# Down products of narrow passes with the relu outputs stationary, and a first turn inside the loop

## The chip, the cores and the metric

One NeuronCore of a Trainium2 chip runs the whole program. TensorE multiplies, ScalarE and VectorE convert and correct, GpSimd starts the indirect transfers, SyncE the large loads. The metric is the time of the device in microseconds for one execution.

## What is computed

The input has 2048 rows of 512 numbers. A graph layer comes first: layer norm, quantised product with a 512 x 512 weight, relu, quantisation, and a product with the 2048 x 2048 adjacency; its output is added to the input. Then a mixture of eight experts follows, of which each token uses one:

```python
probs = jax.nn.softmax(tokens @ gate_w, axis=-1)
expert_idx = jnp.argmax(probs, axis=-1)            # one of E = 8
expert_input = einsum('tec,td->ecd', sec_mask, tokens)
h = relu(einsum('ecd,edf->ecf', expert_input, w1)) # D = 512 -> F = 2048
expert_output = einsum('ecf,efd->ecd', h, w2)      # F -> D
out = einsum('tec,ecd->td', combine_weights, expert_output)
x = x + out
```

Each product runs on values split in two (hi and lo), so that one product costs three matmuls: hi x hi, hi x lo, lo x hi.

## The kernel before

The graph layer takes the first 200 us. The expert stage is a loop of passes, at least one for each expert; a pass handles up to 320 tokens of one expert (HALF), and there are eight passes here. How many tokens a pass has is known on the chip alone (tab_i), so its program is chosen by branches: WIDTHS are 256, 272, 288, 304, 320, and TensorE's code holds a chunk for each. A pass has NC = 4 chunks, and TensorE's loop has one turn per chunk: p is the pass, j (0 to 3) the chunk in it, both worked out from the turn's number qc.

A chunk has four steps. `up` of step i makes 128 rows of h from w1 and the tokens (12 matmuls, weight stationary, tokens moving, into row_acc), ScalarE takes the relu of it as h_hi, VectorE the rest as h_lo, which it tells by the semaphore hl_ready. `down` of step i adds the product with w2 to y_acc (12 matmuls: for each of four blocks k of the output, three with a block of w2 stationary and h moving), so y lies with the output's index on the partitions and tokens along the rows. The order is up 0, up 1, down 0, up 2, down 1, up 3, down 2, down 3. After the last chunk of a pass `y_copy` moves the four blocks to SBUF (two on ScalarE, two on VectorE), and in the turns j = 1, 2, 3 of the next pass TensorE turns them back with `final(c)`: four transposes for each of the three groups c of 128, 128 and 64 tokens. VectorE's `final` multiplies them by the gate's probability and adds the residual, and GpSimd scatters the rows to the output. `rows_turned(c)` transposes the gathered tokens of the next pass in the same turns. `turned_between` holds both and is run at the head of each turn.

ScalarE and VectorE also split the next weights into hi and lo, two pieces per step (lines 523 and 793), from 1 MB loads in a ring of four. The sequence on each engine is the one of the code; nothing reorders it. `wait_apart` is a wait as an instruction of its own. `widest` (lines 1365 to 1377) is the ladder of branches that picks the chunk; line 1357 is the loop itself, lines 1319, 1320, 1329 the branches of `turned_between`, line 1371 those of the ladder.

## Time and profile before

| | us |
|---|---|
| median of 3 runs (668.13 to 671.25) | 668.8 |
| the profiled execution's own time | 668.8 |
| its span | 667.2 |
| TensorE matmul busy | 598.7 |
| VectorE busy | 412.1 |
| ScalarE busy | 296.9 |
| first up product of the expert stage, start | 220.06 |
| passes 1 to 8, from first up product to first up product (the eighth to the transposes at the end) | 53.00, 51.72, 53.79, 51.63, 55.47, 53.81, 51.80, 59.27 |

The page gives busy time by engine and by group. A matmul's busy time is longer than the distance to the next one, since they are pipelined; the starts in the timeline give the distance. "Issue" is time in which an engine waited for nothing that the profile shows. PEldq are the instructions of TensorE's sequencer: branches, register operations, separate waits.

### The profile page before, as it was taken

The page shows a single profiled execution, that of the slowest core. Times are in us where ns is not written, and L with a number is a line of the kernel's source. Part 1 is how long each engine was busy: PE and PEld are TensorE (multiplying, and loading weights), DVE is VectorE, ACT ScalarE, POOL GpSimd, SP SyncE. Part 2 cuts the span into 40 slices and gives each one's busy share as a digit, 9 for nine tenths or more (in the row PEclk, how much of TensorE's full clock was granted, in tenths as well). Part 3 has the DMA queues.
Part 4 walks back from the last instruction along what each step waited for, and adds up shares of the span by engine and source line. Part 5 has one row for each costly group of instructions (what it writes and reads, how often), then busy time and mean ns, then how long its engine had stood idle before and what let it go on. Part 6 is the DMA issues. An engine that isn't in the chain of part 4 may idle for free.

```text
span 667.2 us, 13600 instructions
## 1 busy us (share of the span) xinstructions
PE 598.7 (90%) x4240; PEld 556.4 (83%) x4241; DVE 412.1 (62%) x866; ACT 296.9 (44%) x577; POOL 136.8 (21%) x186
## 2 busy tenths in 40 slices
PE   1799999999972899999999999999999999999991
PEld 1578778888861899999999999999999999999980
DVE  7997685666864456666665666666556666665631
ACT  1788353333211345545444544544445454544420
POOL 3100121111014402001600610520331150060041
PEclk9999989999995899999999999999999999999996
DMA  8504484554112434533653465455453464364011
GB/s 322 247 1 190 152 321 174 189 187 177 62 64 60 157 126 172 229 151 138 241 210 140 172 231 200 155 178 204 191 181 157 167 252 172 142 235 177 26 36 36
DMA packets 21399, 110.45 MB, mean 166 GB/s; under 512 B 5101, under 2 KB 5117, under 8 KB 10752
## 3 DMA queue, kind: packets, MB, share of 16 engines
q1 hardware_dynamic: 12816, 89.15, 35.1%
q0 software_dynamic: 8560, 21.01, 9.0%
q8 instruction: 12, 0.20, 0.1%
q14 instruction: 11, 0.09, 0.0%
HBM read 100.30 MB, written 13.64 MB: 171 GB/s over the span
## 4 chain that ended last, share of the span: by engine, by line
PE 84%; DVE 6%; issue 5%; ACT 2%; DMA 1%; POOL 0%; SPq 0%; DVEq 0%; POOLq 0%; ACTq 0%
PE row_acc L1279 30%; PE y_acc L1290 29%; PE row_acc L1143 13%; PE y_acc L1090 2%; PE y_acc L1137 2%; PE tp L1269 2%; PE tp L1261 2%; PE row_acc L1080 2%; ACT hi L466 1%; DMA x<-x_rows 1%; DVE bn L679 1%; PE tp L1127 1%; DVE lo L625 1%; PE tp L1101 1%; DMA fb<-xn_rows,slot_idx 1%
## 5 line engine op out<-in xcount | busy, mean ns | idle before, releaser
L1279 PE MATMUL row_acc<-S,hi 128*128 x1024 | 200.5, 292 | 21.3 <-issue 21.3
L1290 PE MATMUL y_acc<-fr,hi 128*128 128x256 f32 (+3 forms) x1024 | 196.4, 288 | 0.0
L1279 PEld LDWEIGHTS row_acc<-S,hi 128*128 128x128 f32 x1024 | 162.4, 191 | 28.7 <-issue 28.7
L793 DVE TENSOR_TENSOR lo<-raw,hi 128x512 fp32r<-128x512 f32 x256 | 165.4, 688 | 2.6
L1290 PEld LDWEIGHTS y_acc<-fr,hi 128*128 128x128 f32 x1024 | 161.0, 190 | 0.0
L1279 PE MATMUL row_acc<-S,lo 128*128 x512 | 147.7, 288 | 0.0
L1290 PE MATMUL y_acc<-fr,lo 128*128 128x256 f32 (+3 forms) x512 | 147.2, 287 | 0.0
L523 ACT ACTIVATE hi<-raw 128x512 fp32r<-128x512 f32 x256 | 146.3, 622 | 0.0
L1046 DVE SCALAR_TENSOR_TENSOR fr<-row_acc,fr 128x320 fp32r<-128x320 f32 x128 | 62.7, 490 | 128.9 <-ACT fr L602 128.9
L602 ACT ACTIVATE fr<-row_acc 128x320 fp32r<-128x320 f32 x128 | 56.0, 438 | 165.7 <-PE row_acc L1279 165.0
L1279 PEld LDWEIGHTS row_acc<-S,lo 128*128 128x128 f32 x512 | 97.8, 191 | 0.0
L1290 PEld LDWEIGHTS y_acc<-fr,lo 128*128 128x128 f32 x512 | 97.2, 190 | 0.0
L1143 PE MATMUL row_acc<-S,hi 128*128 128x512 f32 x208 | 85.1, 409 | 0.0
L1143 PE MATMUL row_acc<-S,lo 128*128 128x512 f32 x208 | 82.2, 395 | 0.0
L431 POOL DMA_INDIRECT out_rows<-fb,idx_s x24 | 23.7, 987 | 258.8 <-DVE fb L1006 258.2
L625 DVE SCALAR_TENSOR_TENSOR lo<-raw,con,hi 128x512 fp32r<-128x512 f32 x64 | 44.6, 744 | 6.4 <-ACT hi L466 6.2
L1143 PEld LDWEIGHTS row_acc<-S,hi 128*128 128x128 f32 x208 | 39.7, 191 | 7.8
L1143 PEld LDWEIGHTS row_acc<-S,lo 128*128 128x128 f32 x208 | 39.7, 191 | 7.7
L466 ACT ACTIVATE hi<-raw,con 128x512 fp32r<-128x512 f32 x64 | 42.0, 711 | 5.6 <-PE y_acc L1090 5.5
L570 ACT ACTIVATE S<-tp 128x512 f32 (+3 forms) x27 | 14.2, 526 | 63.1 <-PE tp L1261 63.1
L993 DVE TENSOR_TENSOR S<-tp,S 128x512 f32 (+3 forms) x27 | 16.3, 603 | 30.7 <-ACT S L570 30.7
L385 POOL DMA_DIRECT2D out_rows<-fb x16 | 8.9, 557 | 124.6 <-DVE fb L777 67.7
(194 smaller groups left out, 538.2 us busy)
## 6 DMA issues: line engine op xcount, KB each, us to landing
raw<-experts SPq DMA_DIRECT2D x64, 1024.0 KB, 6.2
raw<-adj_tiles SPq DMA_DIRECT2D x16, 1024.0 KB, 5.3
out_rows<-fb POOLq DMA_DIRECT2D x16, 256.0 KB, 2.4
xn_rows<-x POOLq DMA_DIRECT2D x16, 256.0 KB, 2.3
x<-x_rows SPq DMA_DIRECT2D x3, 1024.0 KB, 10.3
fb<-gnn_weight SPq DMA_DIRECT2D x2, 512.0 KB, 4.7
x<-x_rows SPq DMA_DIRECT2D x2, 512.0 KB, 6.7
fb<-xn_rows,idx_g POOLq DMA_INDIRECT x24, 6.1
```

The source lines that it names most:

```text
L431: nc.gpsimd.indirect_dma_start(out=out[:, :], out_offset=bass.IndirectOffsetOnAxis(ap=idx_s[0:n, c:c + 1], axis=0), in_=xres[0:n, c, :], i ...
L466: nc.scalar.activation(piece(hi, slot, j), piece(raw, slot, j), ACT.Copy if scale is None else ACT.Identity, scale=1.0 if scale is None el ...
L523: nc.scalar.activation(piece(hi, slot, j), piece(raw, item % RING, j), ACT.Copy).then_inc(hi_ready, 1)
L570: nc.scalar.activation(dst, tp[(c + 1) % 2][:, 0:KD * n].rearrange("p (k n) -> p k n", k=KD), ACT.Copy) \
L602: nc.scalar.activation(h_hi[:, s % 2, :], row_acc[s % 2][:, 0:HALF], ACT.Relu) \
L625: v.scalar_tensor_tensor(out=piece(lo, slot, j), in0=a, scalar=scale, in1=b, op0=ALU.mult, op1=ALU.subtract).then_inc(lo_ready, 1)
L793: v.tensor_tensor(piece(lo, slot, j), piece(raw, item % RING, j), piece(hi, slot, j).bitcast(F32), ALU.subtract).then_inc(lo_ready, 1)
L993: v.tensor_tensor(x_lo, tp[(c + 1) % 2][:, 0:KD * n].rearrange("p (k n) -> p k n", k=KD), x_hi.bitcast(F32), ALU.subtract).then_inc(xt_lo, 1)
L1046: v.scalar_tensor_tensor(out=h_lo[:, s % 2, :], in0=row_acc[s % 2][:, 0:HALF], scalar=0.0, in1=h_hi[:, s % 2, :].bitcast(F32), op0=ALU.max ...
L1143: last = mm(row_acc[j % 2][:], part[:, j, jt * P:(jt + 1) * P], S[:, jt, :], start=(jt == 0 and part is hi), stop=(jt == NT - 1 and part i ...
L1279: last = mm(row_acc[i % 2][:, 0:w], a[:, 0, at:at + P], b(k, w), start=(k == 0 and m == 0), stop=(k == KD - 1 and m == 2))
L1290: last = mm(y_acc[k][:, 0:w], a[:, 1, at:at + P], b[:, i % 2, 0:w], start=False, stop=False, skip_group_check=True)
```

## The change

Four things are changed together.

First, passes of at most 256 tokens. Their `down` step takes h as the stationary operand (two blocks of 128 tokens) and w2 as the moving one, 512 columns: six matmuls, into y_acc[0] and y_acc[1], with tokens on the partitions. `y_copy` then takes one block of 512 on each of ScalarE and VectorE, and no `final` transposes are needed: TensorE only adds to fin_full, VectorE's `final` reads y_rows. Whether the pass before was narrow is a branch in each place (`turned_or_rows` on TensorE, If_lt on ScalarE and VectorE, which load the pass's number of tokens in step 13).

Second, TensorE's loop. It keeps chunk_no, pass_no and part_no in registers, which `count_chunk` sets ahead of the last down step, in place of a division at the turn's head.

Third, waits. `up` no longer waits for hl_ready, and `down` waits for lo_ready in its last step alone.

Fourth, the ladder and the first turn. The chunk of 256 columns stands first, behind one compare; the other widths stand in the Else branch behind a second compare, and the ladder `narrowest` leads to them. The gathering and transposing of the first pass's tokens (`first_rows`) is no longer ahead of the loop. It is the loop's first turn, taken because the token registers start at 2T, and its code stands behind all chunks.

```diff
+            def turned_or_rows(count, c):
+                with pe.If_lt(count, WIDTHS[0] + 1):
+                    pe.sem_inc(fin_full[c], 1)
+                with pe.Else():
+                    final(c)
+                pe.nop()
...
             def up(q, i, w, x_hi, x_lo):
                 pe.wait_ge(lo_ready, SPLIT_0 + 2 * FC * q + 2 * i + 1)
-                pe.wait_ge(hl_ready, FC * q + i + 1)
...
+            def down_rows(q, i):
+                if i == FC - 1:
+                    pe.wait_ge(lo_ready, SPLIT_0 + 2 * FC * q + 2 * i + 2)
+                pe.wait_ge(hl_ready, FC * q + i + 3)
+                at = i * STEP
+                for c in range(2):
+                    for a, b in ((h_hi, hi), (h_hi, lo), (h_lo, hi)):
+                        last = mm(y_acc[c][:], a[:, i % 2, c * P:(c + 1) * P], b[:, 1, at:at + D],
+                                  start=False, stop=False, skip_group_check=True)
+                last.then_inc(y_done, 1)
...
+                count_chunk(q)
                 down(q, 3, w)
...
                     with pe.Else():
+                        p = pe.snap(pass_no)
                         wait_apart(pe, fin_ready[2], p + 1, pe_tick)
-                        final(0)
+                        turned_or_rows(tokens_before, 0)
...
+            with pe.Fori(0, n_turns):
+                turned_between()
                 n_tok = pe.snap(tokens)
+                with pe.If(n_tok <= WIDTHS[0]):
+                    chunk(WIDTHS[0])
+                with pe.Else():
+                    with pe.If(n_tok <= T):
+                        narrowest(n_tok, 1, len(WIDTHS) - 1)
                     with pe.Else():
-                        widest(a, mid - 1)
+                        first_rows()
                     pe.nop()
```

On ScalarE and VectorE:

```diff
             def y_copy(p):
-                dve.wait_ge(y_done, NF * p)
-                for k in range(2, KD):
-                    v.tensor_copy(yT[:, k, :], y_acc[k][:, 0:HALF]).then_inc(yt_vec, 1)
+                wait_apart(dve, y_done, NF * p, vec_tick)
+                with dve.If_lt(pass_tokens, WIDTHS[0] + 1):
+                    v.tensor_copy(y_rows[:, 1, :], y_acc[1][:]).then_inc(yt_vec, 2)
+                with dve.Else():
+                    for k in range(2, KD):
+                        v.tensor_copy(yT[:, k, :], y_acc[k][:, 0:HALF]).then_inc(yt_vec, 1)
...
+                    if s == NF - 3:
+                        dve.reg_load(pass_tokens, tab_i[0:1, 2, bass.ds(p, 1)])
```

How TensorE's instructions stand at the head of a turn, in `turned_between` up to the turn j = 2. Before (L1269 is a transpose of `final`, L1261 one of `rows_turned`):

```order
L1319 COMPARE_AND_BRANCH
L1320 COMPARE_AND_BRANCH
L1320 UNCONDITIONAL_BRANCH
L72 ISA
L1269 MATMUL tp<-ident,fb 128x128 x4
L72 ISA
L1261 MATMUL tp<-ident,fb 128x128 x4
L1322 UNCONDITIONAL_BRANCH
L1319 UNCONDITIONAL_BRANCH
L1329 COMPARE_AND_BRANCH
```

and after (L1305 and L1297 are these transposes; L1287 is the branch of `turned_or_rows`):

```order
L1395 COMPARE_AND_BRANCH
L1396 COMPARE_AND_BRANCH
L1397 ISA
L1396 UNCONDITIONAL_BRANCH
L1400 ISA
L1287 COMPARE_AND_BRANCH
L1287 UNCONDITIONAL_BRANCH
L1305 MATMUL tp<-ident,fb 128x128 x4
L1289 UNCONDITIONAL_BRANCH
L72 ISA
L1297 MATMUL tp<-ident,fb 128x128 x4
L1399 UNCONDITIONAL_BRANCH
```

A branch and its jump have come in ahead of the transposes of `final`.

The end of a chunk on TensorE. Before, the end of the chunk of 272 columns and the start of that of 256, which stood last:

```order
L1290 MATMUL y_acc<-fr,hi 128x272 x2
L1290 MATMUL y_acc<-fr,lo 128x272
L1371 UNCONDITIONAL_BRANCH
L1306 ISA
L1274 ISA
L1275 ISA
L1279 ISA
```

and after, the last down step of the chunk of 256 columns with the ladder that now stands behind it:

```order
L1369 ISA
L1324 REGISTER_ALU
L1328 MATMUL y_acc<-hi,fr 128x512
L1328 MATMUL y_acc<-lo,fr 128x512
L1328 MATMUL y_acc<-hi,fr 128x512 x2
L1328 MATMUL y_acc<-lo,fr 128x512
L1328 MATMUL y_acc<-hi,fr 128x512
L1460 UNCONDITIONAL_BRANCH
L1463 COMPARE_AND_BRANCH
L1443 COMPARE_AND_BRANCH x2
L1375 ISA
L1312 ISA
```

The down step is half as many matmuls of 512 columns, the narrow chunk is left by a jump of its own, and a wide chunk lies behind up to four compares.

The end of the loop on TensorE, after the change, behind the last wide chunk; before, the rows L1345 to L1354 that answer to these stood ahead of the loop:

```order
L1445 UNCONDITIONAL_BRANCH x2
L1463 UNCONDITIONAL_BRANCH
L1425 TENSOR_LOAD tab_i
L1426 TENSOR_LOAD tab_i
L1426 ISA x2
L1427 ISA
L1297 MATMUL tp<-ident,fb 128x128 x8
L1297 MATMUL tp<-ident,fb 128x64 x4
L1435 MATMUL tp<-ident,small 16x128
L1465 UNCONDITIONAL_BRANCH
L1462 UNCONDITIONAL_BRANCH
```

The first rows have moved from the loop's front to behind all chunks, and the jumps out of the nested branches stand ahead of them.

## Rows read from the trace of the kernel before

**Rows 1.** The page, part 1: busy us (share of the span) and instructions.

```profile
PE 598.7 (90%) x4240; PEld 556.4 (83%) x4241; DVE 412.1 (62%) x866; ACT 296.9 (44%) x577; POOL 136.8 (21%) x186
```

**Rows 2.** Windows by pass, two of eight: length, busy by engine, clock, DMA.

```profile
273.06:324.78 51.72, 50.05 (x412) 48.91 (x413) 32.53 (x57) 25.67 (x54) 8.51 (x9) 1.00 0.47 181
324.78:378.57 53.79, 52.11 (x412) 50.92 (x413) 32.94 (x57) 26.17 (x54) 13.91 (x15) 1.00 0.49 184
```

**Rows 3.** Groups by shape; timeline (start, us) of 256 and of 512 columns.

```profile
L1290 PE MATMUL y_acc<-fr,hi 128*128 128x256 f32 x512 | 94.5, 284 | 0.0
...
L1290 PE MATMUL y_acc<-fr,lo 128*128 128x256 f32 x256 | 72.4, 283 | 0.0
...
322.58 0.40 PE L1290 MATMUL y_acc<-fr,hi 128*128 128x256 f32 x2
...
323.90 0.28 PE L1290 MATMUL y_acc<-fr,lo 128*128 128x256 f32 x1
...
139.77 0.39 PE L1143 MATMUL row_acc<-S,lo 128*128 128x512 f32 x1
...
141.84 0.39 PE L1143 MATMUL row_acc<-S,hi 128*128 128x512 f32 x1
```

**Rows 4.** Chain of 268 to 290 us (start, us, what); TensorE's waits (total, times, longest).

```profile
272.32 0.74 issue
...
285.04 0.44 PE tp L1269 x4
...
285.91 0.43 issue
...
PE row_acc L1279 <- issue: 21.3, 31, 9.6
```

**Rows 5.** Sequencer by line, 231.4 to 234.5 us: ns min/median/max, first to last start.

```profile
L1319 PEldq COMPARE_BRANCH  x1: 83/83/83, 232.1 to 232.1; - x1
...
L1320 PEldq COMPARE_BRANCH  x1: 203/203/203, 232.2 to 232.2; - x1
...
L1319 PEldq COMPARE_BRANCH  x1: 169/169/169, 233.1 to 233.1; - x1
...
L1360 PEldq MOVE  x1: 29/29/29, 233.3 to 233.3; - x1
...
L1371 PEldq COMPARE_BRANCH  x2: 202/205/208, 233.4 to 233.7; - x2
```

**Rows 6.** VectorE's last h_lo of a chunk and the sequencer's step behind it.

```profile
L1046 DVE SCALAR_TENSOR_TENSOR fr<-row_acc,fr x1: 491/491/491, 231.0 to 231.0; 128x320 fp32r<-128x320 f32 x1
...
L1357 PEldq FUSED_REGOPS  x1: 42/42/42, 231.6 to 231.6; - x1
...
L1046 DVE SCALAR_TENSOR_TENSOR fr<-row_acc,fr x1: 492/492/492, 602.2 to 602.2; 128x320 fp32r<-128x320 f32 x1
...
L1371 PEldq COMPARE_BRANCH  x2: 163/166/169, 602.8 to 603.0; - x2
```

**Rows 7.** First turn: sequencer, timeline, chain, and instruction packets of 211:214 and 216:219.

```profile
L1345 PEldq TENSOR_LOAD <-tab_i x1: 312/312/312, 205.6 to 205.6; - x1
...
206.67 1.97 PE L1261 MATMUL tp<-ident,fb 128*128 128x128 f32 x8 [5.69 <-DMA fb<-xn_rows,slot_idx]
...
210.83 9.23 issue
...
L1371 PEldq COMPARE_BRANCH  x2: 2959/3908/4857, 211.6 to 216.5; - x2
...
q8 instruction: 2, 0.03, 8.2%
...
q8 instruction: 1, 0.02, 1.9%
...
q8 instruction: 12, 0.20, 0.1%
```

**Rows 8.** Timeline of the end: the transposes behind the last pass.

```profile
650.55 1.09 PE L1269 MATMUL tp<-ident,fb 128*128 128x128 f32 x8 [1.17 <-DVE fb L999]
```

More of the change, by code:

```diff
@@ L573, in y_copy @@
             def y_copy(p):
-                act.wait_ge(y_done, NF * p)
-                for k in range(2):
-                    nc.scalar.activation(yT[:, k, :], y_acc[k][:, 0:HALF], ACT.Copy).then_inc(yt_act, 1)
+                wait_apart(act, y_done, NF * p, act_tick)
+                with act.If_lt(pass_tokens, WIDTHS[0] + 1):
+                    nc.scalar.activation(y_rows[:, 0, :], y_acc[0][:], ACT.Copy).then_inc(yt_act, 2)
+                with act.Else():
+                    for k in range(2):
+                        nc.scalar.activation(yT[:, k, :], y_acc[k][:, 0:HALF], ACT.Copy).then_inc(yt_act, 1)
             def split_after_hi(p, s):
@@ L1352, in _, with first_rows @@
-            pe.wait_ge(prob_ready, 1)
-            pe.wait_ge(xt_lo, 2)
-            nc.tensor.transpose(prob_ps, prob, ident[:]).then_inc(prob_done, 1)
-            tokens = pe.alloc_register("tokens")
-            pe.reg_mov(tokens, HALF)
-            with pe.Fori(0, n_pass * NC) as qc:
-                p, j = qc // NC, qc % NC
-                turned_between(p, j)
-                n_tok = pe.snap(tokens)
-                def x_part(part):
-                    return lambda k, w: xT[:, bass.ds(p % 2, 1), part, k, 0:w].rearrange("p a n -> p (a n)")
-                def widest(a, b):
-                    if a == b:
-                        chunk(p, j, qc, WIDTHS[a], x_part(0), x_part(1))
-                        return
-                    mid = (a + b + 1) // 2
-                    with pe.If(n_tok > WIDTHS[mid - 1]):
-                        widest(mid, b)
+            def first_rows():
+                pe.wait_ge(tab_ready, 1)
+                pe.reg_load(tokens_next, tab_i[0:1, 2, 0:1])
+                n_pass = pe.value_load(tab_i[0:1, 3, 0:1], min_val=E, max_val=E + MAX_OVER)
+                pe.reg_mov(n_turns, n_pass * NC + 1)
+                for c in range(NSEG):
+                    pe.wait_ge(gathered[c], 16)
+                    if c == 2:
+                        pe.wait_ge(xt_lo, 1)
+                    rows_turned(c)
+                pe.wait_ge(prob_ready, 1)
+                pe.wait_ge(xt_lo, 2)
+                nc.tensor.transpose(prob_ps, prob, ident[:]).then_inc(prob_done, 1)
@@ new lines, in narrowest @@
+            def narrowest(n_tok, a, b):
+                if a == b:
+                    chunk(WIDTHS[a])
+                    return
+                mid = (a + b - 1) // 2
+                with pe.If(n_tok <= WIDTHS[mid]):
+                    narrowest(n_tok, a, mid)
+                with pe.Else():
+                    narrowest(n_tok, mid + 1, b)
+                pe.nop()
+            pe.reg_mov(tokens, 2 * T)
+            pe.reg_mov(tokens_before, 2 * T)
+            pe.reg_mov(tokens_next, 2 * T)
@@ L1375, in widest @@
                     pe.nop()
-                widest(0, len(WIDTHS) - 1)
+            n_pass = pe.snap(pass_no)
             pe.wait_ge(yt_act, 2 * n_pass + 2)
```

89 lines of the change are left out of this document (62 added, 27 removed).

## The prediction

> **What bounds the kernel now.** I read the page first: TensorE is busy 90% of the span [rows 1], and of its matmuls the two halves of the expert stage, line 1279 (up) and line 1290 (down), are by far the largest groups. The table by pass shows the stage as eight stretches of 52 to 59 us (the second and third stand in [rows 2]), with TensorE busy 97% of each at the upper level of its clock. The groups by shape say how wide they are: 512 + 256 matmuls of 256 columns are 64 down steps of 12, so four passes of 16 steps are narrow [rows 3]; by the order of the timeline they are the 1st, 2nd, 4th and 7th. The other four run 272 (3rd and 6th), 288 (5th) and 304 columns (8th).
>
> Then the chain around the end of a turn: between the last down product and the first up product of the next turn lies "issue", 0.74 us without transposes, 0.43 us behind eight of them [rows 4]. The list of waits has it 31 times, 21.3 us in all, of which 9.6 are the very first up product [rows 4]. So there are two limits: in a turn TensorE's matmuls, between turns its sequencer. What the sequencer does there stands in [rows 5]: a jump at 233.1 and the next instruction at 233.3; a taken branch at 233.4, the next at 233.7; a compare at 232.1 that falls through (83 ns) and the next at 232.2. I price a **jump at 0.23, a taken branch at 0.27, a compare that falls through at 0.14, a register operation or a semaphore at 0.10 us**.
>
> What starts this string of small steps? Not a full queue. In a narrow pass VectorE writes the last h_lo from 231.0 for 491 ns, and the first step follows at 231.6; in the 304 pass it is 602.2 plus 492 ns, then a jump at 602.8 [rows 6]. It is 0.10 to 0.13 us each time, whatever the width (31 turns; the narrow and the widest stand there). The sequencer is held by the wait of the last down step for hl_ready, and then has the whole string before it. The time from the end of the last up product to the next turn is therefore: relu on ScalarE and VectorE, plus string. Matmuls in between are covered.
>
> **The change, part by part.** The profiled execution is the median one (668.8 us for a span of 667.2), so I add to 668.8.
>
> *Down products.* A narrow step takes 12 matmuls of 256 columns now, 6 of 512 after. The first stand 0.120 us apart (322.58 to 323.90 are 11 intervals), matmuls of 512 columns in the adjacency stage 0.230 (139.77 to 141.84 are 9) [rows 3]. A step falls from 1.44 to 1.38 us, which looks like 64 x 0.06 = 4 us. But the third and fourth step of a turn lie behind the last up product, in the time that relu and string set, so only 32 steps count: **-2.0 us** (-4 if all did, 0 if the larger products start less tightly).
>
> *Transposes of finished rows.* Where the pass before was narrow, 12 of them go, 48 in all. At 0.11 us each (8 in 0.88 us [rows 4]) that is 5.2 us of TensorE time, but in a turn whose length is set by the string they are cover, not length. I take 0 for the matmuls and count what stands in their place: a compare that falls through, a semaphore, a jump (0.47), less some 0.05 for issuing four transposes: +0.42 per turn with j = 1 to 3. Where they stay, one taken branch more: +0.27. In turns j = 2, 3 a register move comes too, +0.09.
>
> *The ladder of widths.* The order of instructions shows the same everywhere: one register operation less at the head of a turn (-0.13) and one less in the first up product (-0.10). Then the way to the right chunk and, at its end, out of the nested branches:
> 256: two taken branches become one fall-through, and one jump is new at the end: -0.40 + 0.23 = -0.17.
> 272: taken + through becomes taken + three through (+0.28), and one jump becomes three (+0.46): +0.74.
> 288: +0.41 and one jump more: +0.64. 304: +0.27, two jumps stay two: +0.27.
> With the -0.23 of every turn: -0.40, +0.51, +0.41, +0.04.
>
> *Sum over turns* (three turns j = 1 to 3 of each pass). 1st, 4th, 7th pass (256, transposes stay): 3 x (-0.40 + 0.27) + 0.18 = -0.21 each. 2nd (256, gone): +0.24. 3rd (272, gone): 3 x 0.93 + 0.18 = 2.97. 5th (288, gone): 2.67. 6th (272, stay): 2.52. 8th (304, gone): 1.56. Together +9.3. The seven turns j = 0 mix the way out of one width with the way into the next: ways in 3 x -0.40 + 2 x 0.28 + 0.41 + 0.27 = 0.04, ways out 4 x 0.23 + 2 x 0.46 + 0.23 = 2.07, and -0.19 each for the rest, +0.8. **The string grows by 10.1 us**, and nothing covers it, since "issue" is already above zero in each transition. Nearly all of it falls on wide passes, which the new form of the products does not help. Its bounds: 7 if each step costs two thirds, 12 if gone transposes save no issue time.
>
> *First turn.* The first up product comes at 220.06, 9.6 us after TensorE's last transpose [rows 4]; its data were there 9.23 us earlier, at 210.83 [rows 7]. Two branches at line 1371 take 4.857 and 2.959 us, while two instruction packets of 16 KB start beside the first and one beside the second [rows 7]: that is code not yet loaded. Queue q8 has 12 packets in the whole run [rows 7] and none after 225 us, so each piece is fetched once and the loop then stays loaded. After the change, the far branch (past all chunks to the gathering of first rows) is taken while TensorE waits for the gather, 5.69 us idle before 206.67 [rows 7]. From the last small matmul, 5.7 us and 0.4 before 206.67 (200.6), eight register moves (0.7), a jump, the head of the turn and its branches (1.3) bring it to 202.8. Without a miss the first up product would follow the last transpose by 1.9 us, at 212.0: 8.0 us to gain at most. The far branch now passes four pieces of code instead of two and one; from 4.86 for two and 2.96 for one I get 6.5 (packets asked for 0.7 us apart) to 8.7 us (1.9 each), so it ends at 209.3 to 211.5. Then come the two register loads of line 1425, which take 1.0 us today (205.6 to the transposes at 206.67 [rows 7]), so these start 3.6 to 5.8 us later. The gain is 8.0 less that: 4.4 to 2.2, and 8 if only the target is fetched. I take **-4.5 us**. TensorE's slow start behind the gap is the same before and after, and moves with it.
>
> The Trainium skill, "Runtime: NRT & Kernel Launch", section "Instruction fetch mechanics", says that a taken branch out of the loaded window fetches the target page alone. By that rule the far branch would cost one fetch and the sum would be that of rival B. The Trainium skill, "Advanced Engine Details and Errata", section "Control Flow Timing", gives a jump 51 ns and a compare-and-branch 108 ns; by these prices, as an estimate, the string would grow by some 3 us instead of 10. This trace shows 169 to 223 ns for taken ones and again 60 ns to the next instruction, so the trace's prices stand in the sum.
>
> *Tail.* The last pass is wide. y_copy gets a semaphore step and a taken branch (0.3), TensorE a taken branch ahead of the 8 transposes at 650.55 [rows 8] (0.27), VectorE's final one more (0.1): **+0.7 us**. ScalarE and VectorE also read a register per pass in step 13 (0.4 us); VectorE has 1 us of idle per step (62% busy [rows 1]), which covers it; without that cover it would be 3 us. Their narrow copies (one of 512 for two of 320) are shorter and off the path.
>
> **Sum:** 668.8 - 2.0 + 10.1 - 4.5 + 0.7 = 673.1 us.
>
> **The rivals.**
> A. The sequencer is not tied to hl_ready but to the number of instructions queued. Then wider products put it twice as far ahead in time, and in narrow passes the "issue" vanishes. Twelve transitions at about 0.5 and four at 0.8 give -9.5, all 64 steps count (-2 more), 12 transposes (-1.3), and 0 for the narrow string (it held +0.4): about 660 us. For it: the leads elsewhere in a turn. Against it: [rows 6], the same 0.1 us behind VectorE at three widths. It decides if the first step comes before the last h_lo is written. This one ends on the faster side.
> B. One fetch per far branch: the miss of 2.96 us [rows 7], begun at 202.8, ends at 205.8, hidden under the gather; the first product comes near 212, 3.5 us better than my sum, 669.6. For it: one packet for the second branch. Against it: two for the first, whose target also lay outside.
> C. The nested jumps are folded into one. Then 272 loses 0.46 and 288 0.23 per turn, 8 turns and 4: 4.6 us less, 668.5. Against it: 602.8 and 603.0, two jumps in a row today [rows 6].
> D. Fetches four times 1.9 us, and a new stall in the later relu chain because narrow down steps give VectorE 0.06 us less cover: 2.3 and 1 us more, 676.5.
>
> **How the numbers follow.** Forecast 0.48, A 0.13, B 0.15, C 0.09, D 0.15. A measurement tells 0.5%, 3.3 us, from no change: faster is below 665.5, slower above 672.1. Faster is A and a rest, 0.16. Slower is D and two thirds or more of the forecast, 0.50; between them B, C and the forecast's lower end, 0.34. The range leaves out A and goes to 664.5 below (B and C together, and all 64 steps) and 677.5 above.
>
> **What would show it.** "Issue" before the first up product: 0.9 to 1.4 us in 272 and 288 passes, about as now in narrow ones. Passes of 256 columns shorter by 0.4 us at most besides their first turn, 272 and 288 ones longer by about 3. First up product at 215.6. The first step between turns still 0.1 us behind the last h_lo. If narrow passes fall by over 2 us each, A holds and the forecast is wrong; if wide passes keep their lengths, the price of the ladder is.

## The result and the profile after

The changed kernel takes 680.18 us (median of 4 runs, 677.91 to 680.48) against 668.48 us of the kernel before in the same comparison: 1.0171 times as long, 95% interval 1.0147 to 1.0194, so 11.7 us slower. The forecast was 673.1, its range 664.5 to 677.5: slower was the likelier side, but the time lies 7.1 us above the forecast and 2.7 above the range.

The page of the changed kernel, part 1 (against [rows 1]) and the instruction queue of part 3:

```profile
PE 596.8 (88%) x3808; PEld 533.8 (79%) x3809; DVE 409.0 (60%) x859; ACT 296.0 (44%) x574; POOL 138.7 (20%) x186
...
q8 instruction: 14, 0.23, 0.2%
```

TensorE's busy time is nearly the same and the span is 11 us longer, so most of the time lies between matmuls. The queue that fetches code (q8) has 14 packets where it had 12 [rows 7].

Windows by pass (length, busy of TensorE, its weight loads, VectorE, ScalarE, GpSimd, granted clock, DMA share, GB/s); the 1st, 3rd, 4th, 7th and 8th pass:

```profile
212.50:265.24 52.74, 51.98 (x317) 45.90 (x317) 30.15 (x52) 25.31 (x52) 12.28 (x15) 0.94 0.52 188
316.76:382.17 65.41, 55.43 (x401) 53.83 (x401) 31.82 (x54) 25.66 (x53) 15.27 (x17) 0.92 0.40 152
382.17:433.10 50.93, 49.52 (x317) 43.30 (x317) 33.08 (x57) 25.96 (x53) 11.11 (x12) 1.00 0.53 196
...
598.54:662.00 63.46, 57.84 (x405) 56.31 (x406) 29.00 (x50) 23.37 (x48) 15.03 (x16) 0.97 0.22 84
```

The 4th pass (256 columns) went from 51.63 to 50.93. The 3rd (272) went from 53.79 [rows 2] to 65.41: 11.6 us in one pass, of which the forecast had some 3. Its clock is no longer 1.00 either.

**The first turn**, two rows of TensorE's timeline (start, us, what, idle before):

```profile
207.02 1.97 PE L1297 MATMUL tp<-ident,fb 128*128 128x128 f32 x8 [7.24 <-issue]
...
212.49 0.79 PE L1316 MATMUL row_acc<-S,hi 128*128 x2 [1.64 <-issue]
```

And the branch of the sequencer that leads to the first rows (count, duration in ns as min/median/max, first and last start):

```profile
L1463 PEldq COMPARE_BRANCH  x1: 4290/4290/4290, 201.4 to 201.4; - x1
```

The first up product comes at 212.49 instead of 220.06, where 215.6 was forecast. Two things make up these 7.57 us. The first rows wait for a small table, tab_i, which VectorE writes. In this execution it was written 1.2 us earlier than in the one before the change; that belongs to the stage ahead, which no edit touches. The write before, the write after, and TensorE's first register load after:

```profile
L979 DVE CAST tab_i<-tab x1: 196/196/196, 205.3 to 205.3; 128x64 int32<-128x64 f32 x1
...
L988 DVE CAST tab_i<-tab x1: 194/194/194, 204.1 to 204.1; 128x64 int32<-128x64 f32 x1
...
L1425 PEldq TENSOR_LOAD <-tab_i x1: 324/324/324, 205.8 to 205.8; - x1
```

The far branch takes 4.29 us and ends at 205.74. The table was there at 204.3, so most of the branch is hidden and its last 1.4 us are not: the register load starts as the branch ends, and the idle time before the transposes ends with "issue" where it ended with a DMA [rows 7]. From the table to the transposes it is 2.73 us, where it was 1.16. From the last transpose to the first up product it is 2.01 us, where it was 9.92. So the change itself gains 7.9 - 1.6 = 6.3 us, and the earlier stage gives 1.2 more.

**The third pass.** The sequencer's branches at line 1443, where the first chunk of 272 columns ends:

```profile
L1443 PEldq COMPARE_BRANCH  x2: 287/2477/4667, 327.3 to 327.7; - x2
```

TensorE's timeline around them:

```profile
328.89 0.29 PE L1344 MATMUL y_acc<-fr,lo 128*128 128x272 f32 x1
334.44 1.09 PE L1297 MATMUL tp<-ident,fb 128*128 128x128 f32 x4 [5.26 <-issue]
335.93 0.82 PE L1316 MATMUL row_acc<-S,hi 128*128 x2 [0.40 <-issue]
```

Two jumps lead out of the 272 chunk. The first (287 ns) passes over the 288 chunk; the second, over the chunks of 304 and 320 to the end of the ladder, takes 4667 ns. The code queue (packets, MB, share) in the window 327:334, and at 319:320, beside the turn before it, the first of this width:

```profile
q8 instruction: 3, 0.05, 4.3%
...
q8 instruction: 1, 0.02, 7.1%
```

The transition between those two turns takes 7.04 us from the last down to the first up product, where it took 1.44 before.

**The granted clock.** Three stretches of the changed kernel that have no counterpart before:

```profile
334.40:341.20 6.80, 6.36 (x27) 6.00 (x28) 2.34 (x4) 2.07 (x4) 0.00 (x0) 0.50 0.00 0
368.50:371.90 3.40, 3.40 (x17) 3.40 (x17) 1.42 (x3) 1.47 (x3) 0.55 (x2) 0.50 0.01 0
645.00:648.40 3.40, 3.40 (x16) 3.40 (x15) 0.16 (x1) 0.63 (x2) 1.11 (x2) 0.50 0.01 0
```

0.50 is the lower of the two levels, 1.2 GHz. The turns with these stretches are longer than the same turns before by 2.36, 1.53 and 1.56 us.

The first turn begins at the lower level in both kernels. After the change 5.8 us of it lie there, before it 3.0 (the line of the kernel after comes first):

```profile
212.49:218.30 5.81, 5.81 (x29) 5.72 (x30) 1.78 (x3) 1.76 (x4) 2.89 (x5) 0.50 0.34 88
...
220.06:223.10 3.04, 3.04 (x14) 3.04 (x15) 0.00 (x0) 0.08 (x1) 2.43 (x3) 0.51 0.50 117
```

**Everything together**, from the starts of the first and last products of all 32 turns in both traces: first up product 7.57 earlier; 31 transitions 16.62 longer; the turns themselves 1.25 longer (15 narrow ones shorter by 0.30 to 0.39 each, together 5.0; three dips of the clock 5.45; the first turn 0.88 longer); tail 0.8. 668.8 - 7.57 + 16.62 + 1.25 + 0.8 = 679.9, and the profiled execution's own time is 680.1.

A turn is measured here from the start of its first to the start of its last product, a transition from there to the next first product. To compare with the forecast another cut is better, since the string of steps hangs on the last up product and two down steps lie behind it. From the first to the last up product, the 16 narrow turns are 0.12 us shorter each, 1.9 in sum, when the first turn's low clock is left aside (1.2 us). From a turn's last up product to the next turn's first, the 31 stretches are 13.2 us longer, 4.67 of them in the far jump. **That leaves 8.6 us for the string.** The other 0.21 us by which a narrow turn is shorter only go over into the transition behind it: the last two down steps are shorter, and the last product, being longer, starts earlier before its end.

### The profile page after: what moved, and what is told of

Read it like the earlier page. It is cut to its first block, busy times and chain, and to the rows that moved or that the text cites. A ratio compares the mean times of both kernels' runs of the same rounds, so it can differ in the third digit from the quotient of the medians.

```text
span 678.3 us, 12725 instructions
## 1 busy us (share of the span) xinstructions
PE 596.8 (88%) x3808; PEld 533.8 (79%) x3809; DVE 409.0 (60%) x859; ACT 296.0 (44%) x574; POOL 138.7 (20%) x186
## 4 chain that ended last, share of the span: by engine, by line
PE 80%; DVE 7%; issue 6%; ACT 3%; DMA 2%; POOL 0%; SPq 0%; DVEq 0%; ACTq 0%; POOLq 0%
PE row_acc L1316 31%; PE y_acc L1344 15%; PE y_acc L1328 13%; PE row_acc L1171 11%; PE tp L1297 2%; PE y_acc L1118 2%; PE y_acc L1165 2%; ACT hi L468 1%; PE tp L1305 1%; DVE bn L688 1%; PE row_acc L1108 1%; DMA x<-x_rows 1%; PE tp L1155 1%; DMA fb<-xn_rows,slot_idx 1%; DVE lo L634 1%
## 5 line engine op out<-in xcount | busy, mean ns | idle before, releaser
L1316 PE MATMUL row_acc<-S,hi 128*128 x1024 | 205.9, 298 | 20.5 <-issue 15.3
L1316 PEld LDWEIGHTS row_acc<-S,hi 128*128 128x128 f32 x1024 | 169.6, 196 | 31.1 <-issue 28.4
L1344 PE MATMUL y_acc<-fr,hi 128*128 128x272 f32 (+2 forms) x512 | 101.8, 293 | 0.0
L1316 PEld LDWEIGHTS row_acc<-S,lo 128*128 128x128 f32 x512 | 100.5, 196 | 0.0
L1328 PE MATMUL y_acc<-hi,fr 128*128 128x512 f32 x256 | 88.2, 395 | 0.0
L1344 PEld LDWEIGHTS y_acc<-fr,hi 128*128 128x128 f32 x512 | 81.3, 188 | 0.0
L1344 PE MATMUL y_acc<-fr,lo 128*128 128x272 f32 (+2 forms) x256 | 74.8, 292 | 0.0
L1328 PEld LDWEIGHTS y_acc<-hi,fr 128*128 128x128 f32 x256 | 48.3, 189 | 10.0
L1328 PE MATMUL y_acc<-lo,fr 128*128 128x512 f32 x128 | 50.5, 395 | 0.0
L1344 PEld LDWEIGHTS y_acc<-fr,lo 128*128 128x128 f32 x256 | 48.1, 188 | 0.0
L1171 PEld LDWEIGHTS row_acc<-S,hi 128*128 128x128 f32 x208 | 39.1, 188 | 7.5
```

The lines of the kernel that those rows point to most:

```text
L1171: last = mm(row_acc[j % 2][:], part[:, j, jt * P:(jt + 1) * P], S[:, jt, :], start=(jt == 0 and part is hi), stop=(jt == NT - 1 and part i ...
L1316: last = mm(row_acc[i % 2][:, 0:w], a[:, 0, at:at + P], b(k, w), start=(k == 0 and m == 0), stop=(k == KD - 1 and m == 2))
L1328: last = mm(y_acc[c][:], a[:, i % 2, c * P:(c + 1) * P], b[:, 1, at:at + D], start=False, stop=False, skip_group_check=True)
L1344: last = mm(y_acc[k][:, 0:w], a[:, 1, at:at + P], b[:, i % 2, 0:w], start=False, stop=False, skip_group_check=True)
```

## Experiments

Numbers in brackets are the ratio to the kernel before, with its 95% interval. "In turn" and "transition" are the two kinds of length above.

**1. First rows ahead of the loop.** In the changed kernel:

```diff
+            first_rows()
             with pe.Fori(0, n_turns):
...
                     with pe.Else():
-                        first_rows()
+                        pe.nop()
```

> The changed kernel with the gathering of the first rows placed ahead of the loop again, so that the first turn goes straight into the narrow chunk next to the loop's head. Theory M (a piece of TensorE's code that a jump passes over is not loaded and is fetched when it is first needed, 3 to 5 us each time): the first up product comes at about 212, as in the changed kernel, but the jump at the end of the first chunk over all wide chunks is now the far one and costs 4 to 5 us in the open near 224; the miss of 4.67 us in the third pass may go or stay. About 680, 676 to 685. Theory N (only the far branch to the first rows upset the loading, the order of the chunks is harmless): no step of over 2 us anywhere, 4.7 us off, about 675.5.

683.05 us (1.0223, 1.0182 to 1.0265). The first product came at 209.97, and then two jumps failed to find their code, at the end of the first chunk and at the end of the first 272 chunk:

```profile
L1461 PEldq COMPARE_BRANCH  x1: 4212/4212/4212, 222.0 to 222.0; - x1
...
L1443 PEldq COMPARE_BRANCH  x2: 295/2670/5046, 329.6 to 330.0; - x2
```

Theory N falls. The branch over all chunks to the first rows isn't what makes the later miss; the order of the chunks is enough, with the narrow one at the near end and the loop's end at the far one.

The second jump shows that theory M isn't the whole of it either. It leads to one more jump, at line 1464:

```profile
L1464 PEldq COMPARE_BRANCH  x1: 189/189/189, 335.1 to 335.1; - x1
```

From there it is on to the loop's end at line 1458, and in this kernel only no-operations stand between the two. All eight narrow turns before had run through that loop's end, the first of them behind its own miss at 222.0. So, unless a boundary between two pieces falls within these few instructions, code that had been loaded was fetched again: it wasn't missing because it had been passed over. This run also has five dips of the clock behind its start, two of them behind the misses, two behind gaps of 1.75 and 1.87 us, and one behind two gaps of 1.11 and 1.03 us.

**2. The old form of the down products in the changed kernel**, with its copies, additions and transposes:

```diff
-                if w == WIDTHS[0]:
-                    down_rows(q, i)
-                    return
...
-                        turned_or_rows(tokens_before, 0)
+                        final(0)
```

> The changed kernel with the narrow down products, their copies and their additions in the old form (12 products of 256 columns, transposes of finished rows in every pass); loop, ladder of widths and first turn stay as changed. My theory (the choice between rows and transposes costs more in the string of steps between turns than the wider products save): products +5.0, choice 12 turns x 0.42 + 12 x 0.27 + 16 x 0.09 = -9.7, tail -0.7, in all 5.4 less than the changed kernel, 674.8. Rival (the choice is hidden, only the products count): 4 to 5 us more, 684 to 685. The miss in the third pass should stay near 4.7 us.

668.86 us (1.0010, 0.9988 to 1.0032): 11.3 less than the changed kernel, not 5.4. The miss stays (5.19 us), but there is one dip of the clock, behind it, where the changed kernel had three. So the row form costs the changed kernel more than its own steps; two of the dips, some 3 us, go with it.

**3. The row form alone in the kernel before**, the same functions put in.

> The kernel before with only the new form of the narrow down products (rows out, with its choice of copies, transposes and additions); its loop, waits, ladder of widths and first turn stay as they were. My theory: -5.0 for the products, +9.7 for the choice, +0.7 at the tail: 5.4 more than before, about 673.9. Rival (the choice is hidden): 4 to 5 us less than before, 664. No miss behind the first turn, and the first up product at 220 as before.

677.27 us (1.0142, 1.0098 to 1.0186), 9.2 more. No miss, no dip. Narrow turns are 0.31 to 0.39 shorter, transitions 12.24 longer in sum. The expectation counted the products in another way than the prediction: of the 0.33 per narrow turn, 0.12 are gained and 0.21 go over into the transition behind it. Cut at the last up product, the traces have -2.1 in products, +8.9 in string and +0.8 at the tail, 7.6 in all, and 1.6 more because the first turn ran longer at the low clock. The prediction's own terms for it were -2.0, +9.7, +0.7 = +8.4.

**4. What the string is tied to.** The kernel before:

```diff
-                    nc.scalar.activation(h_hi[:, s % 2, :], row_acc[s % 2][:, 0:HALF], ACT.Relu) \
+                    nc.scalar.activation(h_hi[:, s % 2, 0:256], row_acc[s % 2][:, 0:256], ACT.Relu) \
...
-                    v.scalar_tensor_tensor(out=h_lo[:, s % 2, :], in0=row_acc[s % 2][:, 0:HALF], scalar=0.0,
+                    v.scalar_tensor_tensor(out=h_lo[:, s % 2, 0:256], in0=row_acc[s % 2][:, 0:256], scalar=0.0,
```

> The kernel before with relu and its remainder over 256 of the 320 columns (columns 256 and up of h keep other values, so wide passes compute less than they should). The width of no matmul changes. Theory S (the sequencer stands at the wait for the last h_lo and has the string of steps still before it): the string starts earlier by what the two operations shrink, at most a fifth of 491 ns on VectorE and as much on ScalarE, 0.1 to 0.17 us in 31 turns: 3 to 5 us less. Theory Q (the sequencer is held by the number of queued instructions): no change, within 1 us.

663.32 us (0.9942, 0.9921 to 0.9964), 4.7 less than the before of its comparison. The groups of the two operations (busy, mean ns) in the kernel before:

```profile
L602 ACT ACTIVATE fr<-row_acc 128x320 fp32r<-128x320 f32 x128 | 56.0, 438 | 165.7 <-PE row_acc L1279 165.0
...
L1046 DVE SCALAR_TENSOR_TENSOR fr<-row_acc,fr 128x320 fp32r<-128x320 f32 x128 | 62.7, 490 | 128.9 <-ACT fr L602 128.9
```

and in this one:

```profile
L604 ACT ACTIVATE fr<-row_acc 128x256 fp32r<-128x256 f32 x128 | 49.2, 385 | 165.2 <-PE row_acc L1283 164.3
...
L1050 DVE SCALAR_TENSOR_TENSOR fr<-row_acc,fr 128x256 fp32r<-128x256 f32 x128 | 54.2, 423 | 123.7 <-ACT fr L604 123.7
```

Together they are 53 + 67 = 120 ns shorter, and all 31 transitions are shorter, 14 of them by 0.13 us, the others by 0.06 to 0.27: 4.1 in sum. The widths of the matmuls are the same, and no turn became shorter by more than 0.13 us. The sequencer stands at the wait for the last h_lo, as the prediction held; its rival A falls.

**5. The price of a step.** In the kernel before, at the head of each turn, once and twice:

```diff
             with pe.Fori(0, n_pass * NC) as qc:
                 p, j = qc // NC, qc % NC
+                with pe.If_lt(tokens, 4 * T):
+                    pe.reg_mov(spare, 0)
+                with pe.Else():
+                    pe.nop()
+                pe.nop()
```

> The kernel before with one compare that falls through, one register move and one jump more at the head of every turn. My price of them (0.14 + 0.10 + 0.23 = 0.47 us, nothing covers it): 31 turns x 0.47 = 14.6 us more, about 683, and every transition longer by 0.47. Rival (51 and 108 ns for jump and compare, the figures of the Trainium skill, Advanced Engine Details and Errata, section Control Flow Timing, and as much again for the move: 0.21 to 0.26): 6.5 to 8 us more, 675 to 677. If the steps were covered by queued matmuls: no change.

> The same with two such groups per turn. By price alone 2 x 14.6 = 29 us more than before, 698, each transition 0.94 longer (up to 2.5 us between the turns). Theory D (TensorE's granted clock falls in some turns that follow a gap of over 2.1 us; in the changed kernel and its variants it did so after 1 of 3 such gaps, and after none shorter): this run has dips of the clock behind transitions of 2.3 to 2.5 us, each 1.5 us in its turn, in all 5 to 20 us beyond the price: 703 to 715; the run with one group has none, since its transitions stay near 2.0. Rival (the dips belong to the code misses or to the wide passes' own work): no dips in either, 698.

683.23 us (1.0225, 1.0195 to 1.0254) and 696.28 us (1.0428, 1.0404 to 1.0453): 15.7 and 28.7 more. In the chain of waits of the first of them the transition that read 0.74 [rows 4] reads:

```profile
276.30 1.17 issue
```

One group costs 0.43 us per transition, 13.2 in sum, and two cost 0.81, 25.2 in sum; the rest of the 15.7 and 28.7 us lies mostly ahead of and in the first turn. The price read off single starts in [rows 5] (0.47) is a tenth too high for one group and a seventh for two. The Trainium skill, "Advanced Engine Details and Errata", section "Control Flow Timing", gives 51 ns for a jump and 108 ns for a compare-and-branch. With a register move priced like one of them, that makes 6.5 to 8 us as an estimate; the transitions of this run grew by 13.2, so the measurement disagrees.

The doubled string had no dip at all, though 24 of its transitions take 2.09 to 2.41 us. One window of that run, from its first turn's up products to its end:

```profile
222.00:675.00 453.00, 419.70 (x3291) 406.77 (x3290) 255.46 (x438) 203.85 (x417) 98.58 (x103) 1.00 0.44 163
```

So theory D falls in the form in which it was put: a long transition isn't enough. Most of these transitions are broken up by transposes, and the longest stretch from one matmul's start to the next is 1.90 us.

**6. A straight ladder.** In the changed kernel, in place of the branching one:

```diff
+            def ladder(n_tok, a):
+
+                if a == len(WIDTHS):
+                    first_rows()
+                    return
+                with pe.If(n_tok <= (WIDTHS[a] if a < len(WIDTHS) - 1 else T)):
+                    chunk(WIDTHS[a])
+                with pe.Else():
+                    ladder(n_tok, a + 1)
```

> The changed kernel with one straight ladder (256, 272, 288, 304, 320, first rows) in place of the branching one; every compare that is not met leads to the next, so that the first turn walks through all pieces of the loop's code in order, and a chunk ends in a single jump. Theory M (pieces that a jump passes over are missing later): no step of over 1 us behind the first turn, so the 4.67 us of the third pass go; the walk costs more in the first turn, five steps of 0.7 to 2 us from 202.8 on, first up product between 212 and 219. String: 272 0.7, 288 0.4 a turn less than changed. In all about 680 - 4.7 - 4.5 + 0 to 6: 671 to 677, 673 the likeliest. Theory N (the third pass misses for another reason): a step of 4 to 5 us stays, 677 to 681.

671.45 us (1.0042, 1.0022 to 1.0062), 8.7 less than the changed kernel. The miss of the third pass is gone, and so are all dips of the clock. The string is shorter too: beside the miss, the transitions have 7.3 us less in sum. The price is the walk through the code in the first turn, by the sequencer's branches there:

```profile
L1442 PEldq COMPARE_BRANCH  x5: 234/3079/3339, 202.3 to 212.0; - x5
```

Four of the five take 2.85 to 3.34 us, where 0.7 to 2 were expected; the first product comes at 222.13, 9.6 us later than in the changed kernel. The page has twelve packets of code again, as before:

```profile
q8 instruction: 12, 0.20, 0.1%
```

**7. The same ladder with the old down products.**

> The same straight ladder and first turn in the loop, with the narrow down products in the old form. From the run with the old form alone (668.9, 11.3 less than changed, with its miss of 5.6 us in the third pass): 668.9 - 5.6 - 4 (string of 272 and 288) + 0 to 6 for the walk: 659 to 665, 661 the likeliest. If the miss stays, 665 to 670.

662.38 us (0.9910, 0.9885 to 0.9935). No miss behind the first turn, 12 packets. It is 9.1 less than with the row form. That is what the row form as a whole loses, choice and products together, in a third loop and without dips.

**8. Two forms of the light loop.** The loop that counts in registers and waits twice less per step, with the ladder and the order of chunks of before; in one the first rows stand beside the narrow chunk (`with pe.If(n_tok < 0): first_rows()`), in the other ahead of the loop.

> The loop that counts in registers and has two waits less per step, with the ladder of before (widest chunks first, narrow one last), old form of the down products, and the gathering of the first rows beside the narrow chunk, as the last choice of that ladder. The first turn takes the same two far branches as before (4.86 and 2.96 us), now beside the gather: first up product at 215 to 217, no later miss. String: 0.23 less per turn everywhere, 0.27 more in narrow turns. 668.5 - 7.1 + 4.3 - 4: about 661.5, 658 to 665. If the far jump alone made the later miss (theory N), a step of 4 to 5 us appears in the third pass here too.

> The kernel before with only its loop made light (chunk, pass and part counted in registers, two waits less per step); ladder, down products and first rows ahead of the loop as they were. -0.23 us in each of 31 turns: about 661.4 (660 to 663). The two far branches of the first turn stay in the open, first up product at 219 to 220. If the waits and register steps were hidden, no change: 668.

663.77 us (0.9933, 0.9905 to 0.9962) and 660.56 us (0.9881, 0.9859 to 0.9903). Neither misses again behind the first turn, though both pass over chunks in it: passing over code isn't enough for a later miss. In the second, transitions are 6.5 us shorter in sum, 0.16 to 0.27 in most. In the first, the walk that was to be hidden took 5.00 + 3.34 us and brought the first product to 217.6 only, while each narrow turn pays for one more choice.

**9. Narrow chunk last by one branch.** The light loop, and:

```diff
+                with pe.If(n_tok > WIDTHS[0]):
+                    wide(n_tok, 1)
+                with pe.Else():
+                    chunk(WIDTHS[0])
```

where `wide` is the straight ladder of 272 to 320.

> The light loop with the first rows ahead of it, old down products, and a ladder in which one taken branch leads over all wide chunks to the narrow one at the end, next to the loop's end; the wide chunks stand in a straight ladder and end in one jump. String against the light loop with the ladder of before: narrow turns -0.27, 272 and 288 -0.1, 304 about equal: 5 us less than its 660.6. Theory M adds: the first turn's one far branch passes over four pieces (4 to 5 us in the open instead of 4.86 + 2.96), and the third pass, first to use those pieces, misses once more at 4.7 to 5.9 us. In all 656 to 659. If no later miss appears (N), 652 to 654.

683.79 us (1.0266, 1.0193 to 1.0340): 27 more than forecast, the largest miss of the study. Narrow transitions did fall by 0.4 to 0.65 us. But code is now fetched again and again, where passes change their width or one turn later; the sequencer's long branches behind the first turn:

```profile
L1427 PEldq COMPARE_BRANCH  x1: 3683/3683/3683, 369.8 to 369.8; - x1
...
L1427 PEldq COMPARE_BRANCH  x1: 3439/3439/3439, 531.8 to 531.8; - x1
...
L1427 PEldq COMPARE_BRANCH  x1: 4486/4486/4486, 550.2 to 550.2; - x1
...
L1411 PEldq COMPARE_BRANCH  x1: 3739/3739/3739, 611.5 to 611.5; - x1
```

The page's count of code packets:

```profile
q8 instruction: 21, 0.34, 0.2%
```

Five transitions of 3.8 to 5.3 us, each followed by a dip of the clock, with 0.5 to 2.4 us more in the turns behind them. So theory M as I had it (a piece is missed once, when first needed) doesn't hold: pieces that were there are fetched again, and whether they stay loaded hangs on the path through them. What exactly decides it stays open.

**10. The row form without its choice on TensorE.** In the kernel before with the row form (3.), the transposes are made in every pass again; where rows exist nobody reads them:

```diff
-                        turned_or_rows(tokens_before, 0)
+                        final(0)
```

> The kernel before with the narrow down products in row form, but without the choice between rows and transposes on TensorE: the transposes of finished rows are made in every pass, as before, and their result is left unread where rows exist. ScalarE and VectorE keep their choice. My theory (the loss of the row form, 9.2 us when done alone, is all string of TensorE's sequencer): what is left is the products, 0.06 x 12 in-turn intervals... 3.4 us less than before (16 turns x 0.33, of which 0.12 are given back behind the last step), and 0.4 more at the tail: about 665.5. Rival (the copies and additions of ScalarE and VectorE, or the larger products' later end, carry part of the loss): 668 to 674.

666.18 us (0.9973, 0.9954 to 0.9992), 1.4 less than before and 11.1 less than with the choice. The same edit in the changed kernel:

> The changed kernel without the choice between rows and transposes on TensorE (transposes of finished rows in every pass; row form of the products, loop, ladder and first turn as changed). With the price of the choice that the runs on the kernel before gave (677.3 with, 666.2 without: 11.1 us): 669. The 4.67 us miss of the third pass stays. Theory G (TensorE's granted clock falls behind long stretches without a matmul; in the changed kernel it did behind idle stretches of 5.55, 1.75 and 1.72 us, and those of the last two stand where four transposes are gone): only the dip behind the miss is left, 3 us less: 666. Rival (the dips have another cause): two or three dips stay.

666.82 us (0.9960, 0.9939 to 0.9981): 13.4 less than the changed kernel. Its one miss stays, with one short dip behind it; there is none later, as the window from 346 to 646 us has it:

```profile
346.00:646.00 300.00, 289.55 (x2089) 274.12 (x2088) 175.92 (x300) 139.84 (x285) 75.18 (x79) 1.00 0.45 168
```

The choice that leaves out 48 transposes costs 11 us on TensorE, and 13 in the kernel with the dips.

**11. Longer gaps in the changed kernel**: the group of 5. at the head of each turn.

> The changed kernel with one compare, register move and jump more at the head of every turn, as tried on the kernel before (there 0.43 us in each of 31 turns, no dip of the clock). Price alone: 13.5 us more, 693 to 694. Theory G: the idle stretches in passes whose transposes are gone grow from 1.2 to 1.8 us to 1.6 to 2.2, so that 4 to 8 turns more see a lower granted clock, 1.5 us each: 699 to 706. Rival: the same two or three dips.

694.26 us (1.0368, 1.0326 to 1.0410), 14.1 more. Five turns behind the first have a dip now; the windows at their starts:

```profile
342.40:347.00 4.60, 4.60 (x29) 4.60 (x30) 2.07 (x4) 2.20 (x6) 0.00 (x0) 0.77 0.00 0
358.30:361.70 3.40, 3.40 (x15) 3.40 (x16) 0.69 (x1) 0.32 (x1) 0.00 (x0) 0.52 0.10 37
374.60:378.00 3.40, 3.37 (x17) 3.37 (x18) 0.21 (x1) 0.68 (x2) 1.03 (x2) 0.59 0.01 0
487.80:491.20 3.40, 3.39 (x14) 3.39 (x15) 0.00 (x0) 0.11 (x1) 1.11 (x2) 0.51 0.01 0
660.50:664.00 3.50, 3.50 (x19) 3.50 (x20) 0.81 (x2) 1.31 (x3) 1.11 (x2) 0.70 0.01 0
```

Two more than in the changed kernel, not 4 to 8, and all in wide passes behind a narrow one, where transposes are gone.

**12. The changed kernel once more.**

> The changed kernel once more, for the dips of the granted clock: if they are tied to the idle stretches, the one behind the miss near 328 comes back, and at least one of those in the last turns of the third and eighth pass; if they are chance, others or none. The miss at the third pass comes back at 4 to 5 us. Time 678 to 681.

680.06 us. The miss came back (transition 7.35 us), and so did the dips of the third pass (2.02 and 1.54 us more in their turns); the one in the last turn did not. That they come back at the same turns speaks for a cause in the kernel. The gap ahead of the last turn was 1.70 us here and 1.72 where its dip came.

**13. The two parts that gained, together**: light loop and ladder of before, and the row form without the choice.

> The light loop with the ladder of before and the first rows ahead of it (660.6), and with it the row form of the narrow down products without the choice on TensorE (1.4 us when done alone, 3.3 in its products). 657 to 659.5, below both kernels; if the two disturb each other, 660 to 662.

660.15 us (0.9870, 0.9842 to 0.9899), median of 6. It beats both kernels, but 657 to 659.5 was forecast, and it can't be told from the light loop alone (660.56). Its turns are 5.9 us shorter in sum than those of the light loop (1.1 of them in the first turn, at the low clock) and its transitions 2.4 longer; its first up product came 3.6 us later in the profiled execution (221.54 against 217.93), 3 of them because the stage ahead of it ended later there.

## Why the prediction was wrong

**The step that failed** is the sentence of the first turn that each piece of code is fetched once "and the loop then stays loaded". It was read from the kernel before, in whose order of chunks it is true. With the narrow chunk at the near end it isn't: the third pass, the first to end a wide chunk, waits 4.67 us for its code. Experiment 6 has all pieces walked through in order in the first turn, and the miss is gone; experiment 1 takes the far branch away and keeps the order, and there are two misses. The prediction also priced the pieces that the far branch passes over as fetched on the way. The packet at 319:320, beside the first turn of the 272 chunk, fits a piece that was left out and is asked for later. The long jump doesn't: by experiment 1 its target stands next to code that every turn had run, and in experiment 9 the branches of one line, 1427, wait for code three times behind the first turn. So loaded code is dropped and fetched again, without doubt in experiment 9 and most likely in the changed kernel. What drops it stays open.

The second part of the miss is no step that was mis-sized but one that was not there: three dips of TensorE's granted clock, 5.45 us. They follow long gaps, measured from the start of one matmul to the start of the next: 5.55 us at the miss, 1.75 and 1.72 at the end of wide passes whose transposes are gone. Without the choice (10.) the latter two are gone. But a gap of 1.81 us in the fifth pass had no dip, nor had gaps of up to 1.90 in the doubled string (5.), and two dips (at 354.4 in experiment 1, at 358.1 in 11.) follow two shorter gaps close together. The runs speak for the gaps as one part of the cause; what else must come together is open.

A third, small step failed too: "TensorE's slow start behind the gap is the same before and after, and moves with it". The first product moved by 7.57 us, the end of the low level only by 4.8 (223.1 to 218.3). The first turn's products took 1.2 us longer for it.

Point by point:
- **Products**, forecast -2.0, measured -1.9. The run with the products alone (10.) gives 1.4 less than before, interval 0.5 to 3.1. The reasoning (steps behind the last up product don't count) holds.
- **String**, forecast +10.1, measured 13.2 less 4.67 for the miss: +8.6, above its lower bound of 7. In the wide passes (turns j = 1 to 3) it is 2.77, 2.42 and 1.56 us in the 5th, 6th and 8th pass, where 2.67, 2.52 and 1.56 were forecast; the 3rd, 7.89 less 4.67, had 2.97 for it. What is missing lies elsewhere: the 1st, 4th and 7th pass have -0.50, -0.50 and -0.56 instead of -0.21 each, the 2nd 0.03 instead of 0.24, and the seven turns j = 0 together 0.1 instead of 0.8. Experiment 4 shows what the string is tied to and 5 what its steps cost.
- **First turn**, forecast -4.5, measured -7.57 (-6.1 in experiment 12). 1.2 of it (0.2 in experiment 12) is the stage ahead, which ended earlier; the change itself gave 6.3 and 5.9. The far branch took 4.29 us (4.72 in experiment 12) instead of 6.5 to 8.7. Though it passes over more, it cost no more than the branch of 4.86 us before, with two packets beside each. That is between the sum and rival B, which had one fetch of 2.96 us wholly hidden. The Trainium skill, "Runtime: NRT & Kernel Launch", section "Instruction fetch mechanics", says that a taken branch to a target outside the window forces a fetch of the target's page; the prediction read this as one fetch and no more. Such a fetch is in the trace, but it isn't one alone: two packets start while the branch runs and a third behind it (three in 201 to 207 us). That what isn't fetched now is fetched later in the open was in none of my cases.
- **Tail**, forecast +0.7, measured +0.8.
- **Rival D** (more time for the fetches and a relu stall) had 676.5, the nearest, for reasons that did not occur. C (jumps folded) had 4.6 us less in the passes of 272 and 288 columns, which came out as forecast without it.

The forecast's terms with what they measured: 668.8 - 1.9 + 8.6 - 7.6 + 0.8 = 668.7. The miss (4.67), the dips (5.45) and the first turn's slower products (1.2) bring it to 680.0. By this account the change would have come out about even without the miss and the clock, or 1 us slower had the stage ahead ended as before: its first turn pays for its string. The forecast priced both too dear, the string by 1.5 us and the first turn by 3.1. That the time lies only 7.1 us above the forecast, where the three unforeseen terms make 11.3, is luck.

## What to carry to other kernels

Where one engine's sequencer stands at a wait with all its branches still before it, every branch is on the path: price it by the distance from its start to the next instruction's, and leave out work only if the choice costs less than the work (here 48 transposes of 0.11 us were cheaper than the steps that skip them). Whether a loop with branches stays loaded depends on the order of its parts, and a trace of one order tells nothing about the others: count the packets of the instruction queue of each build, and look for branches of 3 to 5 us, at first at the places where a path is taken for the first time, but not only there. Of this change, the part worth keeping is the loop that counts in registers with two waits less per step: alone, in the old order of chunks, it gives 8.2 us (660.56). No run separates the registers from the waits.

## What the runs showed of the hardware

- In the 18 traces, a long branch beside which one packet of code starts takes 2.8 to 3.7 us (4.2 once, in experiment 1), and one beside which two start 4.3 to 5.3. Such a branch costs only what sticks out beyond a wait that goes on anyway: of 4.29 us at 201.4 in the changed kernel, 1.4.
- The same chunks and nearly the same number of instructions need 12 packets in one order and 21 in another (8. and 9.), and code next to what every turn had run was fetched again (1.).
- TensorE's granted clock went to its lower level behind gaps between matmul starts of 1.72 to 1.89 us in some turns, and stayed at the upper one behind others of 1.62 to 1.90. The two dips at the ends of passes in the changed kernel lasted 3.4 us and cost 1.5 each; the one behind the miss lasted 6.8 and cost 2.4, 2.0 when run again.
- The low level at the start of the expert stage didn't move with the first product: it ended 3.0 us into the first turn before the change and 5.8 us after it.
- The stage ahead of the first turn, which no edit touches, ended up to 3 us earlier or later from one profiled execution to another.
